# Where the stores of the first gather table stand among the clears of start_rows, in a graph network kernel on one core

### What is the reference?

```python
h = jnp.maximum(_layernorm(x, axis=-1), 0.0)
for l in range(3):
    x_i = x[dst]
    x_j = x[src]
    m_in = jnp.concatenate([x_i, x_j, edge_attr], axis=1)
    m = jax.nn.relu(m_in @ msg_w[l] + msg_b[l])
    agg = jax.ops.segment_sum(m, dst, num_segments=n)
    u_in = jnp.concatenate([x, agg], axis=1)
    x = jax.nn.relu(u_in @ upd_w[l] + upd_b[l])
...
msg = jax.nn.relu(x[src]) + EPS          # second block: softmax-weighted sum
e = jnp.exp(logits - seg_max[dst])
agg = jax.ops.segment_sum(msg * (e / denom[dst]), dst, num_segments=N)
out = agg + x
h = jax.nn.relu(out @ W1 + b1)
return h @ W2 + b2
```

### What was edited?

The rule "store g behind clear 15 + g" becomes a table: one store behind clears 12, 14, 16, 18 and 20, two behind 13, 15, 17 and 19. Store 12 stands behind clear 20, where it stood behind clear 27. The waits for `ab_ready` stay in front of each store. Nothing else is changed.

```diff
-FIRST_STORE = 15
+STORES = {12: (0,), 13: (1, 2), 14: (3,), 15: (4, 5), 16: (6,), 17: (7, 8), 18: (9,), 19: (10, 11), 20: (12,)}
...
             for q in range(EARLY_CLEARS, CLEARS):
                 clear(q)
-                if FIRST_STORE <= q < FIRST_STORE + NG:
-                    sp.wait_ge(ab_ready, q - FIRST_STORE + 1)
-                    store_table(q - FIRST_STORE)
+                for g in STORES.get(q, ()):
+                    sp.wait_ge(ab_ready, g + 1)
+                    store_table(g)
```

### What did one profiled run look like?

One profiled execution on the slowest core, in us unless ns is written; L12 is line 12 of the kernel. 1 busy time (PEld: TensorE's weight loads), 2 busy tenths in 40 slices (PEclk: granted clock), 3 DMA queues, 4 the chain that ended last, 5 costly groups with the idle time before them and its releaser, 6 DMA issues. The chain is left out here.

```text
span 7371.0 us, 160410 instructions
## 1 busy us (share of the span) xinstructions
PE 6385.1 (87%) x50295; PEld 3581.2 (49%) x50295; DVE 6476.6 (88%) x9624; ACT 2938.6 (40%) x4203; POOL 5396.7 (73%) x5604
## 2 busy tenths in 40 slices
PE   2799999999799999999789999999967888888886
PEld 2355555555455555555455555555534444444444
DVE  4799999999599999999779999999977999999996
ACT  1243443334233433333333334333324554555553
POOL 3777777777677777777677777777757777777773
PEclk9899999999799999999889999999978999999996
DMA  9244444444244444444324444444423444444442
GB/s 363 73 121 120 119 121 118 119 111 116 58 118 115 115 118 119 112 115 119 95 74 116 120 116 118 120 120 113 117 72 111 133 131 129 135 130 134 131 136 91
DMA packets 1184318, 886.83 MB, mean 120 GB/s; under 512 B 804099, under 2 KB 956742, under 8 KB 1183878
## 3 DMA queue, kind: packets, MB, share of 16 engines
q1 hardware_dynamic: 749878, 384.15, 18.8%
q0 software_dynamic: 179824, 190.12, 12.4%
q10 hardware_dynamic: 254304, 308.44, 11.9%
HBM read 507.75 MB, written 374.35 MB: 120 GB/s over the span
## 5 line engine op out<-in xcount | busy, mean ns | idle before, releaser
L718 POOL DMA_INDIRECT G<-table,idx x5200 | 4978.7, 957 | 1657.4 <-issue 1599.3
L1076 PE MATMUL psN<-oh,pieces 128*64 128x512 bf16 x37632 | 4336.8, 388 | 164.2 <-DVE big L1583 164.2
L1395 DVE TENSOR_SCALAR oh<-away 128x1026 bf16<-128x1026 int16 (+1 forms) x5961 | 3318.7, 619 | 116.3 <-PE psB L1076 19.3
L1076 PEld LDWEIGHTS psN<-oh,pieces 128*64 128x64 bf16 x37632 | 2126.5, 111 | 2127.5 <-DVE oh L1395 192.3
L860 ACT ACTIVATE psN<-pre 128x512 f32<-128x512 f32 x588 | 353.8, 602 | 2748.8 <-DVE pre L1436 2623.1
L1442 DVE TENSOR_TENSOR_SCAN sT<-keep,sT,psN 128x512 f32<-128x512 uint8 x588 | 747.7, 1272 | 57.2 <-ACT psN L860 54.1
L1427 DVE TENSOR_TENSOR_SCAN afill<-keep,afill,psV 128x512 f32<-128x512 uint8 x588 | 748.0, 1272 | 53.6 <-PE psV L1099 48.7
L848 ACT ACTIVATE oh<-apart 128x1026 bf16<-128x1026 bf16 x613 | 650.7, 1062 | 249.7 <-PE psB L1076 146.4
L844 ACT ACTIVATE apart<-away,lane_minus 128x1026 bf16<-128x1026 int16 x613 | 696.2, 1136 | 89.2 <-DVE away L1387 85.0
L1107 PE MATMUL psB<-At,wc 32*128 32x512 f32 x984 | 364.9, 689 | 271.9 <-DMA At<-attr 151.0
L1085 PE MATMUL psS<-ident,sT 128*128 128x128 f32 x2364 | 416.4, 302 | 123.3 <-DVE sT L1442 123.3
(11 more groups left out here) (155 smaller groups left out, 4051.4 us busy)
## 6 DMA issues: line engine op xcount, KB each, us to landing
V<-start_rows SPq DMA_DIRECT2D x1176, 128.0 KB
sums<-So ACTq DMA_DIRECT2D x1176, 128.0 KB
numden<-So ACTq DMA_DIRECT2D x392, 256.0 KB
G<-table,idx POOLq DMA_INDIRECT x5200
near<-layer_rows SPq DMA_DIRECT2D x103, 513.0 KB
start_rows<-So SPq DMA_DIRECT2D x32, 1617.0 KB, 14.0
keep<-keep_d SPq DMA_DIRECT2D x264, 192.0 KB
maxima<-big ACTq DMA_DIRECT2D x196, 256.0 KB
```

What stands on the lines that cost most here:

```text
L718: pool.indirect_dma_start(out=G[:, g, k, h, :], out_offset=None, in_=table, in_offset=bass.IndirectOffsetOnAxis(ap=idx[:, q, c + 2 * k + h ...
L1076: ins = pe.matmul(bank[D * h:D * h + D, :], pieces[:, a, s, :], oh[:, n, h, 0:UE], start=(bank is psD and a == 0 and s == 0), stop=False, ...
L1395: ts(hot_rows(oh_at(q, a), late), away_rows(q, late), float(a), None, ALU.is_equal).then_inc(oh_ready, 1)
```

### How fast was the old version?

| what | value |
|---|---|
| median of three executions | 7390.29 us |
| the profiled execution: time | 7372.85 us |
| the profiled execution: span | 7371.0 us |
| mean granted TensorE clock in it | 0.934 |
| DVE busy | 6476.6 us (88%) |
| PE matmuls busy | 6385.1 us (87%) |
| the largest group of matmuls, L1076 | 4336.8 us busy |
| POOL busy | 5396.7 us (73%) |
| DMA rate from 60 us to about 165 us, slices of 7 us | 381 to 414 GB/s |

### What happened to the run time?

The kernel needs nearly the same time, 0.37% less.

| | before | after |
|---|---|---|
| median of seven executions of each | 7389.55 us | 7363.4 us |
| lowest to highest | 7386.28 to 7393.62 us | 7357.54 to 7366.23 us |
| ratio, 95% interval | | 0.9963 (0.9952 to 0.9973) |
| POOL's first table gather starts | 161.26 us | 133.34 us |
| the scan that opens the edge loop | 300.33 us | 273.10 us |

The kernel became 26.2 us faster by the medians (7389.55 - 7363.4), by 0.37%; the interval of the ratio leaves 20.0 to 35.5 us. The forecast was 30 us.

The account below looks back on a forecast made before the run. The prediction took POOL's wait for the table stores as the chain of the first 300 us; starting POOL 30 us earlier carries to the end, 7390 - 30 = 7360 us, range 7350 to 7373 us.

Parts of the forecast that it names:

- the wait for the stores is the chain of the head: First 300 us: POOL idles 49.86 us for the table stores, then until the first scatter waits only for its own issuing.
- the store would go out near 119 us and take 12 us to land: Last table store, behind clear 20: out near 119 us, 12 us to land, POOL starting near 131 us, 30 us earlier.
- every group would be ready at its new place: Table groups before SP's stores: each made before its store's new place, so SP should hardly wait.
- the reduction's input and the clears would be there in time: Before the first scatter (about 196 us): reduction near 157 us, input ready at 135.9 us; clears landed by then.
- the late load of index rows: Before the edge loop: the load may come behind the last clears, costing DVE up to 10 us, covered by its slack.
- the shift carries through to the end: From POOL's start through the edge loop: the loop starts and ends 30 us earlier, giving 7360 us.
- The TensorE clock as the way to slower: Edge loop: one per cent less clock adds some 44 us to one-hot matmuls, ending near 7404 us; slower given 0.03.

### Why was the prediction right, and where its size was off?

The main cause: POOL cannot gather from the table until the last of thirteen stores has landed, and that store stood behind seven more clears of 1617 KB than its data required. With seven clears fewer ahead it landed 27.9 us earlier (133.3 us against 161.3 us), and the kernel took 7363.4 us instead of 7389.55 us. With that one store alone put back behind clear 27, and the other twelve left early, the kernel took 7388.84 us: the whole gain hangs on where the last store to land stands.

- **That the wait for the stores is the chain of the head, and that POOL from there to the scatters waits for nothing else: right.** POOL's first gather, the reduction over the partitions and the first scatter all moved by 27.7 to 27.9 us.
- **That the store would go out near 119 us and take 12 us to land, so that POOL starts 30 us earlier: the step that was mis-sized.** It went out at 124.55 us and took 8.8 us; POOL started at 133.34 us instead of 131 us. I had taken the earlier place of clear 20 in time (114.4 us), added 2.3 us for seven stores by their bytes, and then a time to land as if it were fixed. Clear 20 moved by 5.8 us, not 2.3. From 75 us on SP was taken up by issues that took long: two stores at 74.72 us took 8.65 us together, and in the waits of SP from 30 to 165 us the time spent on landings of clears fell while that in front of stores rose. Before, and after (what waited for what: us in total, times, longest us):

```profile
SPq L521 <- DMA start_rows<-So: 73.9, 26, 5.1
SPq L490 <- DVE big L1332: 2.0, 2, 1.2
```

```profile
SPq L521 <- DMA start_rows<-So: 64.5, 16, 4.9
SPq L490 <- DVE big L1332: 8.5, 4, 3.1
```

 The second line of each names DVE, but the table groups in question were already made: groups 1 and 2 were ready at 69.3 and 73.2 us, before the stores of 74.72 us. So it is the issue itself that took the time, and not a wait for DVE. The later issue did little harm, since less was left to move ahead of the store. With eight stores in one row behind clear 20, the last went out at 129.1 us and landed at 132 us. What holds in all of them is the count of bytes ahead: seven clears of 1.656 MB at about 407 GB/s are 28.5 us, against the 27.9 us that were measured. The section "Queues, rings and completion order" of the Trainium skill's page "DMA: Bandwidth & Descriptors" says that each DMA engine consumes the descriptors of one ring in order. By that rule a store starts to be moved only behind what stands ahead of it in the ring, and these runs agree, by the same 27.9 us.
- **That every group would be ready at its new place, so that SP hardly waits: right for the groups, not for SP.** No group was late, but SP stood at its issues, as said.
- **That the reduction's input and the clears would be there in time: right.** The seam numbers were made at 135.6 us and needed at 159.3 us; the last clear was issued at 166.6 us and took 13.1 us, so it landed at 179.7 us, 18.8 us ahead of the first scatter. The forecast had the clears busy until some 172 us in the kernel before; there the last one landed at 178.3 us, which had no effect.
- **That the late load of index rows costs DVE up to 10 us out of its slack: right.** It cost 5.41 us, and DVE still idled 32.89 us before the first scan.
- **That the shift carries through to the end: right.** The first scan moved by 27.2 us (300.33 to 273.10) and the median by 26.2 us, with an interval of 20.0 to 35.5 us. With the last store behind clear 24 POOL's start moved by 14.9 us against the changed kernel and the time by 16.6 us; with the stores issued by ACT they moved by 43.6 and 43.7 us.
- **The TensorE clock as the way to slower: it did not come.** The profiled executions had a mean granted clock of 0.934 before and 0.936 after. In the last edge loop it was 0.91 after and 0.92 before, and that loop took 8.5 us longer in the one profiled execution. In four more kernels with the stores at other places it took 1755.1 to 1763.1 us at 0.91 or 0.92, also with POOL starting as late as before, so the 8.5 us cannot be told from scatter; the medians, 1.0 us apart from the shift of the first scan, show no such loss within their interval.

Of the 3.8 us between forecast and result, 2.3 us are the later landing, 0.7 us went between POOL's start and the first scan, and the rest (0.8 us) is within the 9 us over which the timed executions spread; as the interval of the gain is 15 us wide, it is in part luck that the measured gain lies so near the shift. What the rhythm of one or two stores behind a clear is worth: with the old one-for-one rhythm up to clear 19 and eight stores in a row behind clear 20 the kernel took 7365.57 us, no difference that these runs can tell.

### What carries over to other kernels?

When an engine waits for a set of stores, only the one that lands last counts: bring the whole set ahead of as many bulk transfers of its queue as its data allow, and leave none behind. Twelve of thirteen moved forward gained nothing here (7388.84 us); in what rhythm the set goes out made no difference that was measured (7365.57 us against 7363.4 us). While the DMA engines are full, price a place in the queue by the bytes ahead of it and the rate in the trace (here about 4 us per clear of 1617 KB), not by the time of issue plus a fixed time to land. A shift at the head of a long loop was paid in full here, within the scatter, and the idle time of the other engine just before the loop was a sign of it: DVE stood idle for 31.65 us before the first scan, and for 32.89 us after the change.

### What did the runs show of the hardware?

- From the start of its issue, one and the same 32 KB store took 12.1 us (before), 8.8 us (the change) and 3.0 us (eight stores in a row) to land, with the DMA engines moving 400 or 401 GB/s from 75 to 165 us in all three.
- An issue on SP or ACT is not cheap while the DMA engines are full. On SP, in the changed kernel, a table store took 0.37 us in later layers, and 1.15 to 5.44 us among the clears. On ACT, three stores went out in 0.38 to 0.44 us and the fourth in 3.03 us, and then all but one (1.29 us) took 7.9 to 16.2 us each, although SP's clears were on another queue. An engine that computes and issues loses that time for its work: ACT's copies show idle times of 9.35 us and 15.77 us put down to "issue". What inside the chip holds the issue was not tried here.
- SP's long issues did not leave the DMA engines empty: from 75 to 125 us they moved 407 GB/s before and 397 GB/s after the change, and 410 GB/s with eight stores in a row.
